# Spreading the gathered edge groups of a five-layer graph network: three in the tail steps in place of six

## The chip, the core and the metric

One core of one Trainium2 chip. The metric is the device time of one execution in microseconds (us). The kernel before takes 6477.07 us, the median of 3 runs (6475.02 to 6480.55).

## What is computed

A graph network of five layers over 12,500 nodes of 64 features and 200,000 edges sorted by destination, each with 32 attributes. Cut to what matters:

```python
for l in range(W1.shape[0]):
    h = _leaky(x @ W1[l] + b1[l]) @ W2[l] + b2[l]
    e = _leaky(edge_attr @ We1[l] + be1[l]) @ We2[l] + be2[l]
    msg = h[src] * e * dot_scale[l]
    agg = jax.ops.segment_sum(msg, dst, num_segments=n)
    out = x + agg * res_w[l]
    x = (out - mu) * jax.lax.rsqrt(var + LN_EPS) * ln_g[l] + ln_b[l]
```

A first layer norm with a ReLU stands ahead of the layers, and a residual sum behind them. All of it is float32.

## The kernel before, in words

A preparation sorts part of the edges into slots; then five layers follow. In each layer the edges go two ways. The first 101,376 (the nodes with most edges) are **slot groups**: 126 of them (`NB`), each of 8 tiles of 128 slots, whose source rows come as a plain block of `h_rows` and are picked by a product with a one-hot matrix. The other edges are **gathered groups**: 98 (`GA`), each of up to 1024 edges, whose source rows come one by one through indirect DMAs that GpSimd issues, up to 8 for a group (776 a layer: group 6 holds spilled edges and has 5, the last has 3). GpSimd issues them in order of the groups from the moment that the layer's `h` rows are stored (lines 807 to 818). It may be up to 9 groups ahead (`RING_SLOTS`): the source list of group k + 9 is loaded by SP once the message of group k is made (line 677).

The order of the other engines is written out by hand: `edge_steps` (line 439) unrolls `STEPS` = 132 steps per layer, 126 slot steps and 6 tail steps, and each engine has its own `step(s, part)`. Slot group s belongs to step s. Which step takes a gathered group is said by `a_before(s)` (line 96), the groups taken ahead of step s, and `a_at(s)` (line 100), the group of step s or none. `IN_LOOP` (line 90) groups are spread evenly over the 126 slot steps; the rest stand in the tail steps. A group that `a_at(s)` names is spread over three steps:

- In step s - 2, TensorE makes its hidden layer (`hidden_of`, line 976), ScalarE a tenth of it (line 1252) and VectorE the leaky result (line 1676).
- In step s - 1, TensorE makes the edge rows (`edge_out`, line 980), VectorE the one-hot of the window (line 1684) and the bias (line 1680).
- In step s, VectorE waits for the gathered rows and multiplies (the message, line 1764), TensorE sums the messages into two windows of 80 nodes (`window_sums`, line 1016), and VectorE adds them to the node state (line 1732).

A slot group does the same by lines 976, 980, 1676 and 1680, with a gathering product (line 1053), its message on line 1771, a wide one-hot (line 1684) and chunk sums (line 1029); a chunk is 14 slot groups, and the one-hot is from 360 wide in the first chunk to 48 in the last. VectorE's step begins with the gathered message, then the slot message. TensorE waits for the gathered message ahead of `edge_out` of the next group, and SP ahead of the source list and then the slot loads of step s + 3.

The nodes are 14 tiles of 896. A tile whose edges are all in is normalized and, but for the last layer, sent through the next layer's node products, in parts spread over the steps of a tile slot: 12 slots in the loop, 9 steps each, and two of 3 steps in the tail (`TAIL_SLOTS`, `TAIL_STEPS`). A planner on the device gives each tile the first slot by which its windows and chunks are in (lines 121 to 134 give the counts). In a tail slot the first step holds the centering (lines 832 and 833), the square (1196), the variance (838) and the root (1201); the second the reciprocal (1618), the norm (1623), the affine part (1289, in the last layer 1286) and the first node product (845); the third the second one, the leaky result (1613), the rows of `h` (860) and their bias (1646), in the last layer the residual sum (1816). The last tile follows the steps in two pieces (`pieces`).

The waits that order the tail on TensorE:

```python
if m is not None:
    pe.wait_ge(hid_acted[0], l * GA + m + 1)
    edge_out(hidden[:, 0, m % 2, :], e_ps).then_inc(e_ready, 1)
...
if now is not None and now != SPILL_AT:
    pe.wait_ge(hid_acted[0], l * GA + a_before(s + 3))
    window_sums(now)
```

In the layers, line numbers of helpers stand for several uses: line 980 is a group's `edge_out` and a slot group's.

Of the kernel before, what the change touches and what calls it, by code (L numbers as in the profile page):

```python
# [42 lines left out]
FIRST_SLOT = 2  # L43
TAIL_SLOTS = 2
TAIL_STEPS = 3
RECORD_BUFS = 6
NEAREST = 12582912.0

# [21 lines left out]
def build(nc, a, N, D, E, ED, L):  # L70
# [10 lines left out]
    GA = GR + 1  # L81
    BUCKETS = FW * SUB
    BG = BUCKETS // TPG
    NB = CHUNKS * BG
# [2 lines left out]
    DUMP = SPILL + GROUP  # L87
    SPILL_TILES = -(-SUBS * SPILL_CAP // TILE)
    STEPS = NB + TAIL_SLOTS * TAIL_STEPS
    IN_LOOP = GA - TAIL_SLOTS * TAIL_STEPS  # L90
    NCA = GR * TPG
    widths = chunk_widths(N, E)
    order = tile_order(NT)
# [1 line left out]

    def a_before(s):

        return -(-max(s, 0) * IN_LOOP // NB) if s <= NB else min(IN_LOOP + s - NB, GA)

    def a_at(s):  # L100
        return a_before(s) if 0 <= s < STEPS and a_before(s + 1) > a_before(s) else None
# [19 lines left out]
    def windows_before(s):  # L121

        k = a_before(s)
        return 2 * (k - (k > SPILL_AT))
# [8 lines left out]
    NS = TAIL0 + TAIL_SLOTS  # L133
    slot_steps = [SLOTS * (FIRST_SLOT + k) for k in range(TAIL0)] + [NB + TAIL_STEPS * k for k in range(TAIL_SLOTS)]

    assert D == 64 and ED == 32 and GB0 * GROUP == EPT * TILE and NB % SLOTS == 0 and BG % 2 == 0
    assert GA % 2 == 0 and BUCKETS % TPG == 0 and SUB * 2 == TPG and BG == NT
    assert all(t > 0 for t in real_tiles) and EPT % REC_TILES == 0 and SUBS == PHASES[-1][1]
    assert a_at(0) == 0 and a_before(BG) > SPILL_AT and SUBS * SPILL_CAP <= GROUP and max(widths) <= WMAX
    assert max(16 * TPG * L * (GA // RING_SLOTS + 1), NG * L * FW, NG * L * 32, ADDS * L) < 2 ** 15  # L140
    assert NT <= 32 and 2 * GR <= 256
# [6 lines left out]
    with ExitStack() as ctx:  # L148
# [6 lines left out]
        def sem(name):  # L155
            return ctx.enter_context(nc.semaphore(name))
# [123 lines left out]
        PAIR = D + REC  # L280
        assert RECORD_BUFS * HALF <= TPG * WMAX + HALF
        slot_records = x_packed[:, 0:RECORD_BUFS * HALF].rearrange("p (v t r) -> p v t r", v=RECORD_BUFS, r=D)
        paired = slot_records.rearrange("p v (j side) r -> p v j (side r)", side=2)
# [35 lines left out]
        record_sent = [sem(f"record_sent{v}") for v in range(2)]  # L319
        slots_landed = [sem(f"slots_landed{v}") for v in range(RECORD_BUFS)]  # L320
        rel_taken, turn_ready, turned_out, row_ready, hot_made = (
# [109 lines left out]
        def slot_at(i):  # L431

            if NB <= i < NB + TAIL_SLOTS * TAIL_STEPS:
                return TAIL0 + (i - NB) // TAIL_STEPS, "tail", (i - NB) % TAIL_STEPS
            if 0 <= i < NB and i // SLOTS >= FIRST_SLOT:
# [76 lines left out]
        def _(sp):  # L512
# [85 lines left out]
            def first():  # L598
# [7 lines left out]
                def fetch(p):  # L606
                    v = p % RECORD_BUFS
                    if p >= RECORD_BUFS:
                        sp.wait_ge(turn_ready, p - RECORD_BUFS + 1)
                        sp.wait_ge(rel_taken, p - RECORD_BUFS + 1)  # L610
                    sp.dma_start(slot_records[:, v, :, 0:REC],
                                 slots[p * GROUP:(p + 1) * GROUP, :].rearrange("(t q) r -> q t r", q=TILE)
                                 ).then_inc(slots_landed[v], 16)
# [1318 lines left out]
```

## Time and profile before

| | us |
|---|---|
| median of 3 runs | 6477.07 |
| lowest, highest | 6475.02, 6480.55 |
| the profiled execution's own time | 6486.53 |
| its span, first to last instruction | 6484.7 |
| mean granted TensorE clock, share of full speed | 0.886 |

The profile is of one execution. Engines: PE is TensorE's matmuls and PEld its weight loads, DVE is VectorE, ACT ScalarE, POOL GpSimd, SP the queue that issues most plain DMAs. Times in its rows are us from the span's start, unless ns is said; L12 is line 12 of the kernel. In a row of the timeline the first number is the start, the second how long it took, and the brackets hold how long the engine was idle before and what ended that. The ends of matmuls are modelled. "issue" is time in which an engine waited for nothing that the profile shows. Layers are counted from 1 here: layer 1 has its loop from 1244 to 2202 us, layer 2 from 2307 to 3264, layer 5 from 5492 to 6417.

### The profile page before, as it was taken

Reading aid. Unit: us, or ns where it says so; the run is one execution under the profiler, and the core shown is the slowest. Engines: PE = TensorE matmul, PEld = TensorE weight load, DVE = VectorE, ACT = ScalarE, POOL = GpSimd, SP = SyncE. Lnnn points to the kernel's source line nnn. Section 1 sums busy time; section 2 is a strip of 40 time slices with the busy share of each in tenths; the row PEclk is TensorE's granted clock in tenths of the full one; section 3 lists DMA queues with packets and bytes.
Section 4 is the critical chain, followed back from the end, with each engine's and each line's share of the span. In section 5 each row is a group of like instructions: output and inputs, shape, how many; then the busy total and the mean of one; then the engine's idle time right before and its main releaser. Section 6 shows DMA issues by size and latency. Waiting matters only on the chain.

```text
span 6484.7 us, 169144 instructions
## 1 busy us (share of the span) xinstructions
PE 5552.7 (86%) x63332; PEld 3637.9 (56%) x63333; DVE 5172.2 (80%) x7991; ACT 1136.5 (18%) x1726; POOL 4526.1 (70%) x4793
## 2 busy tenths in 40 slices
PE   6776899988888788988878898888898887888887
PEld 2222444456666555666645666655566664556665
DVE  8997644598888678888759888867888885998886
ACT  0000311111222211122211122221112222111111
POOL 5777777766777367777737777755777773777776
PEclk9998555699999789999979999988999997999997
DMA  3111299755566345556635555644555663556664
GB/s 138 26 26 44 60 245 244 196 139 141 144 151 162 100 123 135 154 144 162 160 79 136 145 150 150 163 119 111 132 154 146 154 166 76 138 150 155 160 176 112
DMA packets 733545, 886.20 MB, mean 137 GB/s; under 512 B 325488, under 2 KB 502976, under 8 KB 731568
## 3 DMA queue, kind: packets, MB, share of 16 engines
q1 hardware_dynamic: 568480, 703.64, 41.1%
q0 software_dynamic: 152144, 154.93, 11.3%
q10 hardware_dynamic: 12096, 16.53, 0.7%
q8 instruction: 530, 8.68, 0.6%
q14 instruction: 295, 2.42, 0.1%
HBM read 749.51 MB, written 125.06 MB: 135 GB/s over the span
## 4 chain that ended last, share of the span: by engine, by line
PE 59%; DVE 21%; issue 13%; DVEq 4%; ACT 2%; DMA 1%; POOL 0%; SPq 0%; ACTq 0%; POOLq 0%
PE bank L980 15%; PE bank L1029 10%; PE bank L1053 7%; PE bank L976 6%; PE bank L922 4%; PE bank L1016 4%; PE bank L879 3%; DVE arena L1764 3%; PE bank L860 2%; DVE arena L1676 2%; PE bank L845 2%; DVE arena L1422 2%; DVE arena L1684 2%; DVE x_packed L1684 2%; PE bank L901 2%
## 5 line engine op out<-in xcount | busy, mean ns | idle before, releaser
L793 POOL DMA_INDIRECT arena<-h_rows,src x3855 | 3673.0, 953 | 1588.7 <-issue 1252.5
L980 PEld LDWEIGHTS bank<-w2s,arena 128*128 128x128 f32 x8960 | 1154.8, 207 | 945.8 <-DVE arena L1764 600.7
L980 PE MATMUL bank<-w2s,arena 128*128 128x128 f32 x8960 | 1288.8, 299 | 393.6 <-DVE arena L1764 331.4
L780 POOL DMA_INDIRECT slots<-arena,slot_index x792 | 787.4, 994 | 267.2 <-issue 241.6
L1053 PEld LDWEIGHTS bank<-arena 112*64 112x64 f32 x20160 | 643.9, 138 | 288.5 <-issue 268.5
L1053 PE MATMUL bank<-arena 112*64 112x64 f32 x20160 | 729.5, 226 | 59.8 <-issue 54.3
L976 PE MATMUL bank<-x_packed,edge_w 64*128 64x512 f32 x1260 | 718.8, 651 | 1.3 <-DMA x_packed<-slot_attr 1.2
L1252 ACT ACTIVATE arena<-bank,tenth 128x512 f32<-128x512 f32 x490 | 335.5, 685 | 2159.5 <-PE bank L976 2159.5
L976 PE MATMUL bank<-nodes_state,edge_w 64*128 64x512 f32 x980 | 581.6, 675 | 113.0 <-DVE nodes_state L1745 65.6
L1684 DVE TENSOR_TENSOR arena<-bank,slot_rel 128x2880 f32<-128x2880 f32 (+8 forms) x315 | 592.4, 1881 | 51.0 <-issue 44.7
L1684 DVE TENSOR_TENSOR x_packed<-bank,slot_rel 128x2880 f32<-128x2880 f32 (+8 forms) x315 | 592.1, 1880 | 48.9 <-issue 42.3
L1252 ACT ACTIVATE x_packed<-bank,tenth 128x512 f32<-128x512 f32 x630 | 430.0, 683 | 683.3 <-PE bank L976 683.3
L1680 DVE TENSOR_TENSOR arena<-bank,b2s 128x512 f32<-128x512 f32 x630 | 433.0, 687 | 129.4 <-PE bank L980 126.2
L1676 DVE SCALAR_TENSOR_TENSOR arena<-bank,edge_w,arena 128x512 f32<-128x512 f32 x490 | 366.1, 747 | 210.1 <-ACT arena L1252 207.2
L1029 PE MATMUL bank<-arena 64*64 64x288 f32 (+8 forms) x10080 | 531.0, 350 | 0.0
L1029 PE MATMUL bank<-x_packed,arena 64*64 64x288 f32 (+8 forms) x10080 | 529.2, 349 | 0.0
L1676 DVE SCALAR_TENSOR_TENSOR arena<-bank,edge_w,x_packed 128x512 f32<-128x512 f32 x630 | 468.3, 743 | 17.6 <-ACT x_packed L1252 16.6
L1771 DVE TENSOR_TENSOR arena<-arena,bank 128x512 f32<-128x512 f32 x630 | 429.2, 681 | 28.0 <-PE bank L1053 25.6
L1732 DVE TENSOR_TENSOR nodes_state<-nodes_state,bank 64x80 f32 x970 | 227.2, 234 | 273.5 <-PE bank L1016 121.4
L1016 PE MATMUL bank<-arena 128*64 128x80 f32 x7760 | 410.5, 253 | 20.5 <-DVE arena L1676 13.6
L1684 DVE TENSOR_TENSOR arena<-bank,rel 128x640 f32<-128x640 f32 x485 | 396.8, 818 | 0.0
L1029 PEld LDWEIGHTS bank<-arena 64*64 64x64 f32 x10080 | 316.1, 138 | 130.4 <-issue 9.2
(198 smaller groups left out, 5702.0 us busy)
## 6 DMA issues: line engine op xcount, KB each, us to landing
arena<-slot_pick SPq DMA_DIRECT2D x630, 448.0 KB
arena<-h_rows SPq DMA_DIRECT2D x630, 224.0 KB
x_packed<-slot_attr SPq DMA_DIRECT2D x630, 128.0 KB
nodes_state<-attr_t SPq DMA_DIRECT2D x485, 128.0 KB
arena<-h_rows,src POOLq DMA_INDIRECT x3855
slot_pick<-arena SPq DMA_DIRECT2D x126, 448.0 KB
x_packed<-slots SPq DMA_DIRECT2D x127, 136.0 KB, 4.8
slots<-arena SPq DMA_DIRECT2D x9, 1904.0 KB, 22.2
```

Of the source, the lines that this page charges most:

```text
L780: pool.indirect_dma_start(slots, bass.IndirectOffsetOnAxis(ap=slot_index[:, t:t + 1], axis=0), records[:, v, j, :], None).then_inc(record_ ...
L793: pool.indirect_dma_start(to[0:n, at:at + D], None, table, bass.IndirectOffsetOnAxis(ap=index[0:n, t:t + 1], axis=0)).then_inc(landed(t), 16)
L976: return pe.matmul(hid_ps[k][:, :], edge_w[rows_of, 0:P], attributes, start=True, stop=True)
L980: mm = pe.matmul(to[:, j * P:(j + 1) * P], acts[:, j * TILE:(j + 1) * TILE], w2s[:, :], start=True, stop=True)
L1016: mm = pe.matmul(win_ps[side * D:(side + 1) * D, 0:WIN], msg[:, 0, at:at + D], pick[:, k % 2, side * TPH + j, :], start=(j == 0), stop=(j ...
L1029: mm = pe.matmul(sum_ps[half][side * D:(side + 1) * D, 0:w], msg[slots_of, 1, at:at + D], slot_places[i % 2][slots_of, k * w:(k + 1) * w], ...
L1053: mm = pe.matmul(slot_ps[half * D:(half + 1) * D, k * D:(k + 1) * D], source_pick[0:ROWS, i % 2, slot:slot + D], source_rows[0:ROWS, i % 2 ...
L1252: return act.activation(hid_tenth[k], hid_ps[k][:, :], ACT.Identity, scale=SLOPE, bias=tenth[:, :])
L1676: return dve.scalar_tensor_tensor(out, hid_ps[k][:, :], edge_w[:, 2 * P + D:2 * P + D + 1], hid_tenth[k], ALU.add, ALU.max)
L1680: return dve.tensor_tensor(out.rearrange("p (t f) -> p t f", f=D), of.rearrange("p (t f) -> p t f", f=D), b2s[:, :].unsqueeze(1).to_broadc ...
L1684: return dve.tensor_tensor(out, column_ps[:, 0:n].unsqueeze(1).to_broadcast((P, tiles, n)), where.unsqueeze(2).to_broadcast((P, tiles, n)) ...
L1771: dve.tensor_tensor(msg[:, 1, :], slot_e, slot_ps[:, :], ALU.mult).then_inc(slot_msg_ready, 1)
```

## The change

Three groups are left for the six tail steps, in steps 126, 128 and 130, in place of one in each; the other 95 (before 92) are spread evenly over the 126 slot steps. Nothing else changes.

```diff
+TAIL_GROUPS = 3
...
-    IN_LOOP = GA - TAIL_SLOTS * TAIL_STEPS
+    IN_LOOP = GA - TAIL_GROUPS
...
     def a_before(s):
 
-        return -(-max(s, 0) * IN_LOOP // NB) if s <= NB else min(IN_LOOP + s - NB, GA)
+        return -(-max(s, 0) * IN_LOOP // NB) if s <= NB else min(IN_LOOP + (s - NB + 1) // 2, GA)
```

## Rows read from the trace of the kernel before

**Rows 1.** The page: busy time of each engine; the chain that ended last, by engine

```profile
PE 5552.7 (86%) x63332; PEld 3637.9 (56%) x63333; DVE 5172.2 (80%) x7991; ACT 1136.5 (18%) x1726; POOL 4526.1 (70%) x4793
PE 59%; DVE 21%; issue 13%; DVEq 4%; ACT 2%; DMA 1%; POOL 0%; SPq 0%; ACTq 0%; POOLq 0%
```

**Rows 2.** Busy time by stretch: loop and tail of layer 2

```profile
core 0: us, PE busy (x) PEld busy (x) DVE busy (x) ACT busy (x) POOL busy (x), PEclk, DMA share, GB/s
2307.00:3264.00 957.00, 855.18 (x11929) 612.95 (x11930) 824.01 (x1146) 185.84 (x280) 725.19 (x761) 0.96 0.60 150
3264.00:3354.00 90.00, 58.39 (x278) 36.33 (x276) 38.20 (x65) 18.91 (x29) 2.82 (x4) 0.60 0.10 25
```

**Rows 3.** GpSimd's gathers, line 793, in layers 2 and 5: first and last start

```profile
L793 POOL DMA_INDIRECT arena<-h_rows,src x771: 909/952/1382, 2291.4 to 3266.7; - x193
...
L793 POOL DMA_INDIRECT arena<-h_rows,src x771: 912/952/1242, 5479.1 to 6453.0; - x193
...
  issue: 236.3, 775
```

**Rows 4.** Chain that ended last, start of layer 5: a gather's landing, the third message

```profile
5507.99 4.52 DMA arena<-h_rows,src
...
5512.60 0.70 DVE arena L1764
```

**Rows 5.** VectorE's slot messages, line 1771, in layer 2: first and last start

```profile
L1771 DVE TENSOR_TENSOR arena<-arena,bank x126: 676/681/692, 2307.6 to 3264.0; 128x512 f32<-128x512 f32 x126
```

**Rows 6.** Timeline, TensorE in loop steps at the end of layer 3

```profile
4314.27 2.05 PE L980 MATMUL bank<-w2s,arena 128*128 128x128 f32 x16
...
4316.25 0.78 PE L1016 MATMUL bank<-arena 128*64 128x80 f32 x16
...
4318.79 1.09 PE L976 MATMUL bank<-nodes_state,edge_w 64*128 64x512 f32 x2
...
4320.57 1.15 PE L980 MATMUL bank<-w2s,arena 128*128 128x128 f32 x8 [0.68 <-DVE arena L1771]
```

**Rows 7.** Timeline, start of layer 3: group 3's last gather, step 3's slot message

```profile
3392.94 0.95 POOL L793 DMA_INDIRECT arena<-h_rows,src  x1 [0.30 <-issue]
...
3394.72 0.68 DVE L1771 TENSOR_TENSOR arena<-arena,bank 128x512 f32<-128x512 f32 x1
```

**Rows 8.** Timeline, tail of layer 3: roots, reciprocals and what stands between

```profile
4340.00 0.63 ACT L1201 ACTIVATE std<-bank,eps 128x448 f32<-128x448 f32 x1 [2.08 <-PE bank L838]
...
4343.09 2.08 PE L980 MATMUL bank<-w2s,arena 128*128 128x128 f32 x8
...
4347.50 2.95 DVE L1618 RECIPROCAL rstd<-std 128x448 f32<-128x448 f32 x1
...
4359.67 3.15 PE L860 MATMUL bank<-node_w,y_act 128*112 128x64 f32 x16 [1.27 <-DVE y_act L1613]
...
4364.76 2.07 PE L980 MATMUL bank<-w2s,arena 128*128 128x128 f32 x8
...
4369.33 1.85 PE L832 MATMUL bank<-nodes_state,center 64*128 x2 [1.23 <-DVE nodes_state L1732]
...
4375.39 0.63 ACT L1201 ACTIVATE std<-bank,eps 128x448 f32<-128x448 f32 x1 [2.07 <-PE bank L838]
...
4378.39 1.34 PE L1016 MATMUL bank<-arena 128*64 128x80 f32 x16
...
4380.77 2.95 DVE L1618 RECIPROCAL rstd<-std 128x448 f32<-128x448 f32 x1
```

**Rows 9.** Timeline, layer 5: slot message of step 124, group messages, affine part, square

```profile
6412.36 0.68 DVE L1771 TENSOR_TENSOR arena<-arena,bank 128x512 f32<-128x512 f32 x1
...
6421.34 0.69 DVE L1764 TENSOR_TENSOR arena<-arena,bank 128x512 f32<-128x512 f32 x1
...
6469.17 0.76 ACT L1286 ACTIVATE final<-normed,ln_w 128x448 f32<-128x448 f32 x1 [8.22 <-DVE normed L1623]
...
6474.60 0.36 ACT L1196 ACTIVATE square<-bank 128x224 f32<-128x224 f32 x1 [4.67 <-PE bank L833]
```

## The prediction

> **What bounds the kernel now.** I read the page first. TensorE is busy 86% of the span and holds 59% of the chain that ended last, VectorE 80% and 21%, and GpSimd, which issues nothing but gathers in the layers, shows 70% [rows 1]. Those shares are means over a preparation and five layers, so I went on to the view by stretches. A layer has a loop of 126 steps and then a tail; the loop of layer 2 takes 957 us with TensorE busy 855 at a granted clock of 0.96, its tail 90 us with TensorE busy 58 at 0.60 [rows 2]. The loop is a tight cycle of TensorE and VectorE; the tail is a chain of hand-overs in which TensorE runs mostly at the lower level.
>
> Third, the gathers. In layer 2 the 776 gathers (771 and 5 of the spill group) start from 2291.4 to 3266.7, in layer 5 from 5479.1 to 6453.0; the idle time that the profile names in layer 5 is 236.3 us of "issue" in 775 pieces, 0.30 each, and no wait for a source list [rows 3]. So GpSimd isn't held back by the loop: it issues one gather every 1.257 us (973.9/775), 10.05 us a group, from the layer's start on, and the loop either keeps behind it or waits. Before, 92 groups in a 957 us loop ask for one per 10.4 us; after, 95 ask for one per 10.07. That is the margin that the change spends. A gather has landed 4.52 us after it started: in layer 5 VectorE's third message waited for exactly that one [rows 4].
>
> **The change part by part.** *(a) Three more groups in each loop.* Steps without a group fall from 34 to 31. The 126 slot messages of a layer give the step lengths [rows 5]. I sorted the 120 lengths of steps 4 to 123 of layer 2 by which of the steps s, s+1 and s+2 carries a group, with a level of its own for each chunk and each place in a tile slot (least squares): without a group in s a step is 0.77 us shorter, without one in s+1 0.90, without one in s+2 0.10; together 1.77 a group, 5.3 for three, with a standard error of 1.2 on the three. The rows of one step agree: with a second edge product L980 takes 2.05 in place of 1.15, the window product L1016 0.78, and half of the pair L976 0.55, in all 2.2 us of TensorE, of which a little hides [rows 6]. Ends: 0, where all of it falls into time in which TensorE waits for VectorE, and 2.8, what a group costs in the tail (c). I take 5.3 a layer, since the fit is on these very steps. In layer 5 it costs nothing, since (d) is later than it.
>
> *(b) A wait at the start of layers 2 to 4.* The first four groups move to steps 0 to 3; before, step 3 had none and group 3 stood in step 4. Layer 3's gathers are one group per 10.05 us from 3354.0; group 3's last one started at 3392.94, so its rows are there 4.52 us later [rows 4], at 3397.5. Step 3's slot message began at 3394.72, the group's message has to stand 0.6 ahead of it, at 3394.1 [rows 7]. So step 3 now waits 3.3 us (2.8 to 3.3 in layers 2 to 4, worked out alike); I take 3.0. Ends: 0, if later steps take it up, and 3.3. What is queued behind it: on VectorE the slot message, the one-hots and the biases of that step; TensorE waits for both messages ahead of L980; SP waits for the message ahead of the next source list and then the slot loads. They all slip, hence the full 3.0. Layer 1 starts with its groups gathered far ahead, and pays nothing.
>
> *(c) The tail, layers 1 to 4.* Steps 126, 128 and 130 keep a group, 127, 129 and 131 lose theirs; with each go one L976, one L980, one L1016, two window adds, a message and its biases, and on SP a 4 KB source load and a 128 KB attribute load, which SP now issues in the loop among loads that run two steps ahead, at no cost. What lies on the path is read from layer 3 [rows 8]. From the first root's end (4340.63) to the reciprocal (4347.50) are 6.87 us: L976, L980, L1016 and the adds. What stays is one L980 of 2.08, then its bias and the hand-overs, for which I leave 1.35, in all 3.4: 3.45 saved. From the end of L860 (4362.82) to the centering L832 (4369.33) are 6.5; one L980 of 2.07 and some 1.45 of register reads and waiting stay: 3.0 saved. From the second root's end (4376.02) to its reciprocal (4380.77) are 4.75; L1016 of 1.34, its adds of 1.04 and 0.4 stay, the L980 ahead of it goes: 1.95 saved. Step 128 hides its L980 behind the wait for the leaky result, and step 131 its window product behind ScalarE's bias: nothing. In all 8.4 us a tail, 2.8 a group. Ends: 5.0, where these products ran at the higher level [rows 6], and 10.5, with hand-overs that go too.
>
> *(d) Layer 5.* Its loop is shorter, its gathers are as slow, so they become the bound. Group 94 is taken in step 124 now. Its last gather is the 757th, which starts at 5479.1 + 756 x 1.257 = 6429.1 and lands at 6433.6; step 124's slot message now stands at 6412.4 [rows 9], and (a) and (b) put it off by some 8 us: about 13 short. So step 124 waits. Then group 95, in step 126, lands at 6443.7 (the 765th), about when the two steps between, 9.0 us before [rows 9], get there. Before, step 126's message began at 6421.34 [rows 9]: the tail begins 22.4 us later. It is shorter by the 8.4 of (c), and by one thing more: before, the last window is added in step 131, ahead of the last tile, whose first square began at 6474.60, though ScalarE was free from 6469.93 [rows 9]; now that window goes in step 130, and 4.7 us go. 22.4 - 13.1 = 9.3 us later. Ends: 5 and 13, by the same ends for the tail.
> The Trainium skill (DMA: Bandwidth & Descriptors, Anatomy of one DMA — SWDGE path) gives such a transfer about 2.0 us and its bytes at 436 GB/s, for these 32 KB some 2.1 us. The trace shows 4.52 [rows 4], so the measurement decides; by the page layer 5 and the three waits of (b) would each be 2.4 us shorter, and the whole sum -4 in place of +6.
>
> *(e)* The planner's counts change with the groups (line 134's steps see more windows), but worked through with the reference's destinations all 13 tiles keep their slots, 12 and 13 in the tail: nothing.
>
> The sum: -4 x 8.4 + 4 x 5.3 + 3 x 3.0 + 9.3 = +5.9 us. The profiled execution took 6486.53 (span 6484.7), 9.5 above the median of 6477.07; it would be 6492.4, and the median 6483. A change of 0.2%, 13 us, is about what a measurement of this kernel can tell from none.
>
> **The rivals.** *Slower, the loop:* a group costs as much in a loop step as in the tail, 2.8. For it: VectorE is as full as TensorE there, with one message, a one-hot, a leaky, a bias and two adds a group. Then the move gains nothing in layers 1 to 4 and only the waits are left: 5.9 + 4 x 3 x 1.03 = +18, 6495. It decides from 2.4 us a group on, where 13 us are reached. *Slower, the clock:* the tail has fewer products, and what still runs at the higher level there falls to the lower one, as between one loop step and the tail: L980 1.15 to 2.08, L1016 0.78 to 1.34 [rows 6, 8]. One of each on the path is 1.5 us a tail; with as much again for the node products, not all of it on the path, I take 2.5: +12.5, in all +18, 6495. Against it: the granted clock of the tail, 0.60, is near 0.5 already.
> The Trainium skill (TensorE: Matmul & The Clock Gate, What's actually happening) says that the throttled state is the default and activity releases it, which speaks for this second rival; the trace agrees in kind, with 0.96 in the loop and 0.60 in the tail [rows 2].
> *Faster:* the moved groups fit into the 102 us that TensorE isn't busy in a loop and cost nothing: 5.9 - 21.2 = -15, 6462. Against it: the fit's 1.77 is over four standard errors from 0. *The gathers land sooner,* by two of GpSimd's pitches, 2.5 us: the three waits of (b) and the one of (d) shrink by so much, 5.9 - 10 = -4, 6473, no change. Against it: the one landing that a wait shows [rows 4]. *Nothing moves:* something else, such as the last tile, sets every layer's end: 6477. Against it: the tail's steps are in the chain of each layer.
>
> **How the numbers follow.** Forecast 0.50 (its own range, by the ends of (c) and the error of (a), 6473 to 6490), the dear loop 0.17, the clock 0.10, the free loop 0.16, early landings 0.04, nothing 0.03. The two slower ones make 0.27; of the forecast's share I give 0.02 to each side. So faster 0.18, same 0.53, slower 0.29. From 6461, the free loop, to 6498, both slower ones with their bounds, 8 in 10 is held.
>
> **What would show it.** In the profile after: loops of layers 1 to 4 of about 962 to 965 us; step 3's message waiting some 3 us for "DMA arena<-h_rows,src" in layers 2 to 4; tails of 82 us in place of 90; in layer 5 many such waits from about group 80 on, the last message of a loop step at 6434 plus what layers 1 to 4 shift, gathers that end as long after the layer's start as now, and 50 us from group 95's message to the end of the span, where 63.4 stand now from step 126's message. I am wrong if the loops lengthen by over 9 us or under 2, if layer 5 shows no waits for gathers, or if the tails shrink by less than 5.

## The result, and the profile after

The changed kernel takes 6456.88 us, the median of 7 runs (6448.29 to 6464.62), against 6480.55 for the kernel before, run beside it (7 runs, 6475.02 to 6497.47). The ratio is 0.996, its 95% interval 0.9949 to 0.9971: faster by 0.4%. The forecast was 6483, 6461 to 6498; the time lies 4 us below that range.

The traced execution of the changed kernel took 6457.48 (span 6455.7), 29.0 less than the traced one of before. To see where, both spans were cut at each layer's first gather and at its first and last slot message (steps 0 and 125):

| stage, us | before | after | difference | forecast |
|---|---|---|---|---|
| up to layer 1's first slot message | 1244.6 | 1242.0 | -2.6 | 0 |
| loops of layers 1 to 4 | 3826.4 | 3835.6 | +9.2 | +21.2, and +9.0 of waits |
| tails of layers 1 to 4 | 358.8 | 318.4 | -40.4 | -33.6 |
| from first gather to first slot message, layers 2 to 4 | 49.3 | 48.9 | -0.4 | 0 |
| layer 5, first gather to the end | 1005.6 | 1010.9 | +5.3 | +9.3 |

The page of the changed kernel, busy time and the chain by engine:

```profile
PE 5500.8 (85%) x63332; PEld 3612.2 (56%) x63333; DVE 5171.0 (80%) x7991; ACT 1134.5 (18%) x1726; POOL 4527.6 (70%) x4793
PE 50%; DVE 18%; issue 14%; POOL 12%; DVEq 3%; ACT 2%; DMA 1%; ACTq 0%; SPq 0%; POOLq 0%
```

The instruction counts are those of [rows 1], and yet TensorE is busy 52 us less: how long a product takes goes with the granted clock, and products moved out of the tails, where it is about 0.6, into the loops, where it is 0.96. GpSimd is new in the chain, with 12%. Busy time by stretch, loop and tail of layer 2, then of layer 5, columns as in [rows 2]:

```profile
2296.89:3255.39 958.50, 857.16 (x12010) 615.65 (x12011) 832.79 (x1164) 187.63 (x282) 726.54 (x762) 0.97 0.62 150
3255.39:3335.84 80.45, 47.10 (x199) 29.05 (x197) 28.36 (x47) 16.83 (x26) 1.26 (x3) 0.53 0.08 22
...
5459.45:6405.25 945.80, 819.28 (x11787) 589.77 (x11788) 817.11 (x1141) 159.83 (x251) 716.46 (x753) 0.96 0.63 154
6405.25:6455.71 50.46, 28.50 (x136) 16.23 (x135) 23.47 (x34) 7.67 (x14) 11.36 (x12) 0.56 0.12 32
```

From the first slot message to the last, layer 2's loop grew by 2.1 us, from 956.4 to 958.5, though it holds three more groups, and TensorE's busy time in it by 2.0; its granted clock is 0.97, before 0.96 (the 957.00 of [rows 2] is a window in whole us). The tail lost 9.5 us, and its clock fell from 0.60 to 0.53.

**The wait at step 3.** VectorE's messages of layer 3 wait for gathered rows once, for 0.2 us. GpSimd's and VectorE's timelines there:

```profile
3374.80 0.95 POOL L794 DMA_INDIRECT arena<-h_rows,src  x1 [0.30 <-issue]
```

```profile
3374.07 3.16 DVE L1685 TENSOR_TENSOR x_packed<-bank,slot_rel 128x2880 f32<-128x2880 f32 x1
3377.41 0.69 DVE L1765 TENSOR_TENSOR arena<-arena,bank 128x512 f32<-128x512 f32 x1 [0.18 <-DMA arena<-h_rows,src]
```

Group 3's last gather starts 38.96 us after the layer's first, as before [rows 7], and its message stands 2.61 us later: the rows were there after 2.6, not 4.52. VectorE's one-hot ended at 3377.23, so they were 0.18 late. VectorE was ready 41.39 us after the layer's first gather, 1.3 later than the 40.1 that the reckoning had. Layers 2 and 4 show no such wait.

**The tail.** Layer 3's tail by its landmarks, timelines of ScalarE, VectorE and TensorE, to be held against [rows 8] (lines after the added one are numbered one higher):

```profile
4325.09 0.63 ACT L1202 ACTIVATE std<-bank,eps 128x448 f32<-128x448 f32 x1 [2.07 <-PE bank L839]
...
4353.11 0.63 ACT L1202 ACTIVATE std<-bank,eps 128x448 f32<-128x448 f32 x1 [2.07 <-PE bank L839]
```

```profile
4328.55 2.94 DVE L1619 RECIPROCAL rstd<-std 128x448 f32<-128x448 f32 x1
...
4356.45 2.95 DVE L1619 RECIPROCAL rstd<-std 128x448 f32<-128x448 f32 x1
```

```profile
4316.25 1.34 PE L1017 MATMUL bank<-arena 128*64 128x80 f32 x16 [1.56 <-DVE arena L1677]
4319.03 1.85 PE L833 MATMUL bank<-nodes_state,center 64*128 x2 [1.44 <-DVE nodes_state L1733]
...
4337.69 1.33 PE L1017 MATMUL bank<-arena 128*64 128x80 f32 x16 [1.90 <-DVE arena L1677]
4338.95 1.86 PE L846 MATMUL bank<-nodes_state,node_w 64*128 x2
4342.06 3.24 PE L861 MATMUL bank<-node_w,y_act 128*112 128x64 f32 x16 [1.25 <-ACT y_sum L1208]
4345.09 2.02 PE L981 MATMUL bank<-w2s,arena 128*128 128x128 f32 x8
4347.05 1.86 PE L833 MATMUL bank<-nodes_state,center 64*128 x2
```

The same window products, centering and node products in the trace of before:

```profile
4332.28 0.77 PE L1016 MATMUL bank<-arena 128*64 128x80 f32 x16 [0.48 <-DVE arena L1676]
4334.90 1.01 PE L832 MATMUL bank<-nodes_state,center 64*128 x2 [1.85 <-DVE nodes_state L1732]
...
4356.65 0.77 PE L1016 MATMUL bank<-arena 128*64 128x80 f32 x16
4357.39 1.01 PE L845 MATMUL bank<-nodes_state,node_w 64*128 x2
```

From step 125's slot message (4310.07 after, 4324.98 before) on, the 9.4 us come out piece by piece. To the first root's end 15.65 in both: the products left out there are paid for by L1017 and the centering at the lower level, 1.34 and 1.85 for 0.77 and 1.01. From there to the reciprocal 2.83, before 6.87: -4.04. To the end of the node products L861 16.75, before 15.32: +1.43, which is L1017 and L846 at 1.33 and 1.86 for 0.77 and 1.01. To the centering 1.75, before 6.51: -4.76. To the second root's end 6.69 in both. To its reciprocal 2.71, before 4.75: -2.04. From there to the next layer's first gather 33.8 in both.

**Layer 5.** The gathers of line 794 from layer 5's start on, what GpSimd waited for and who waited for the gathers:

```profile
L794 POOL DMA_INDIRECT arena<-h_rows,src x771: 905/952/1407, 5444.8 to 6419.2; - x193
...
  issue: 236.2, 775
...
who waited for it (us, times):
  DVE arena L1765: 21.4, 10
```

And the chain that ended last, ahead of step 124:

```profile
6394.12 0.95 POOL arena L794
6395.06 0.30 issue
6395.37 2.62 DMA arena<-h_rows,src
6398.04 0.04 issue
6398.09 0.70 DVE arena L1765
```

The gathers take 974.4 us from first to last start, as before (973.9, [rows 3]); now the messages wait for them. One of the ten waits, 3.2 us, is that of the layer's third message, which waits as long in the kernel before [rows 4]; the other nine, 18.2 us, come from group 76 on. The chain runs back along GpSimd's issues: that is the 12%.

### The profile page after: what moved, and what is told of

Read it like the earlier page. It is cut to its first block, busy times and chain, and to the rows that moved or that the text cites. A ratio compares the mean times of both kernels' runs of the same rounds, so it can differ in the third digit from the quotient of the medians.

```text
span 6455.7 us, 169151 instructions
## 1 busy us (share of the span) xinstructions
PE 5500.8 (85%) x63332; PEld 3612.2 (56%) x63333; DVE 5171.0 (80%) x7991; ACT 1134.5 (18%) x1726; POOL 4527.6 (70%) x4793
## 4 chain that ended last, share of the span: by engine, by line
PE 50%; DVE 18%; issue 14%; POOL 12%; DVEq 3%; ACT 2%; DMA 1%; ACTq 0%; SPq 0%; POOLq 0%
PE bank L981 12%; POOL arena L794 12%; PE bank L1030 8%; PE bank L1054 5%; PE bank L977 5%; PE bank L923 4%; PE bank L880 3%; PE bank L1017 3%; PE bank L861 2%; DVE arena L1765 2%; PE bank L846 2%; DVE arena L1423 2%; DVE arena L1677 2%; PE bank L902 2%; DVE arena L1432 2%
## 5 line engine op out<-in xcount | busy, mean ns | idle before, releaser
L981 PE MATMUL bank<-w2s,arena 128*128 128x128 f32 x8960 | 1271.3, 298 | 412.5 <-DVE arena L1765 363.5
L977 PE MATMUL bank<-nodes_state,edge_w 64*128 64x512 f32 x980 | 568.6, 661 | 105.5 <-DVE nodes_state L1746 66.6
L1685 DVE TENSOR_TENSOR x_packed<-bank,slot_rel 128x2880 f32<-128x2880 f32 (+8 forms) x315 | 592.4, 1881 | 49.3 <-issue 42.7
L1017 PE MATMUL bank<-arena 128*64 128x80 f32 x7760 | 405.2, 251 | 35.7 <-DVE arena L1677 29.4
L1017 PEld LDWEIGHTS bank<-arena 128*64 128x64 f32 x7760 | 323.5, 146 | 119.3 <-DVE arena L1677 41.5
```

Source lines behind the costliest of these rows:

```text
L977: return pe.matmul(hid_ps[k][:, :], edge_w[rows_of, 0:P], attributes, start=True, stop=True)
L981: mm = pe.matmul(to[:, j * P:(j + 1) * P], acts[:, j * TILE:(j + 1) * TILE], w2s[:, :], start=True, stop=True)
L1017: mm = pe.matmul(win_ps[side * D:(side + 1) * D, 0:WIN], msg[:, 0, at:at + D], pick[:, k % 2, side * TPH + j, :], start=(j == 0), stop=(j ...
L1685: return dve.tensor_tensor(out, column_ps[:, 0:n].unsqueeze(1).to_broadcast((P, tiles, n)), where.unsqueeze(2).to_broadcast((P, tiles, n)) ...
```

## The experiments

**Where the empty steps lie.** The changed loop holds 95 groups and 31 empty steps. A phase shifts all empty steps by some places and leaves the counts as they are.

```diff
+PHASE = 63
...
-        return -(-max(s, 0) * IN_LOOP // NB) if s <= NB else min(IN_LOOP + (s - NB + 1) // 2, GA)
+        return -(-(s * IN_LOOP - PHASE) // NB) if 0 < s <= NB else 0 if s <= 0 else min(IN_LOOP + (s - NB + 1) // 2, GA)
```

> 95 groups in the loop as in the changed kernel, but the pattern is put off by half a group, so that the steps without a group fall beside other tile parts and chunk ends. The loop is read from the slot message of step 0 to that of step 125, as the mean of layers 1 to 4: 956.6 us before, 958.9 changed. Theory P (a group costs about 1.8 us in a loop step, as the fit had it, and the changed kernel's pattern happens to fall well): the loop moves by 2 us or more, towards 962. Theory C (a group costs only some 0.8 us in a loop step, wherever it stands): the loop stays within 1 us of 958.9.

The same phase with the 92 groups and six tail groups of before:

```diff
-TAIL_GROUPS = 3
+TAIL_GROUPS = 6
+PHASE = 63
...
+        return -(-(s * IN_LOOP - PHASE) // NB) if 0 < s <= NB else 0 if s <= 0 else min(IN_LOOP + s - NB, GA)
```

> 92 groups in the loop and six in the tail as before, with the pattern put off by half a group. Theory P: the loops of layers 1 to 4 leave 956.6 us by 2 us or more, either way. Theory C: within 1 us of 956.6. The tails and the last layer stay as before under both: about 90 us from the slot message of step 125 to the next layer's first gather.

Busy time by stretch, the loop of layer 2, first of 95 groups, then of 92, both at the phase of 63:

```profile
2311.45:3276.30 964.85, 862.85 (x11992) 620.10 (x11992) 831.51 (x1162) 187.74 (x283) 726.58 (x764) 0.96 0.62 149
```

```profile
2299.73:3253.42 953.69, 849.70 (x11916) 608.11 (x11916) 823.53 (x1144) 186.59 (x280) 722.62 (x759) 0.97 0.62 150
```

Mean loops of layers 1 to 4: 964.3 with 95 groups and 954.5 with 92, where the unshifted pair has 958.9 and 956.6. So the first loop moved by 5.4 us and the second by 2.1 the other way, both as Theory P has it, the second just beyond its bound of 2. The difference of three groups is 9.8 at one phase and 2.3 at the other. The whole took 6494.59 and 6468.86, one run each, beside 6486.24 for the kernel before. So no fixed price of a group holds; the place of the empty steps moves the loop as well.

Two more phases of each: the diffs are those above with PHASE 31 and 94 (95 groups), 31 and 90 (92 groups).

> 95 groups in the loop, three in every other tail step, the pattern put off by a quarter of a group. With the next three runs it tells the price of a group from that of TensorE's clock: loops of layers 1 to 4 (slot message of step 0 to that of step 125) and the granted clock in them were so far 956.6 us at 0.963 (before), 958.9 at 0.966 (changed), 964.3 at 0.956 and 954.5 at 0.966 (both put off by half a group, with 95 and 92). Theory K: a loop takes 956.6 + 1.8 x (groups - 92) + 0.7 us for each 0.001 by which the granted clock is under 0.963, within 2 us; that is, the fit's price of a group was right, and the changed kernel gained about 3 us a loop because its pattern of empty steps let the clock fall less often. Theory C: the price is 0.8 or less and the clock follows the length: at the same clock 92 and 95 groups differ by under 2.5 us.

> As the run before, with 95 groups put off by three quarters of a group. Theory K: the same formula, within 2 us; Theory C: no more than 2.5 us above the 92-group loops of the same clock.

> 92 groups in the loop and six in the tail as before, put off by a quarter of a group. Theory K: the formula with 92 groups: 956.6 us at a clock of 0.963, 0.7 us more for each 0.001 less. Theory C: the same length as a 95-group loop of the same clock, within 2.5 us.

> 92 groups in the loop and six in the tail as before, put off by about three quarters of a group. Theory K: the formula with 92 groups, within 2 us. Theory C: the same length as a 95-group loop of the same clock, within 2.5 us.

| groups in the loop, phase | loop, mean of layers 1 to 4 | granted clock in it | loop and tail |
|---|---|---|---|
| 92, 0 (before) | 956.6 | 0.963 | 1046.3 |
| 92, 31 | 963.0 | 0.957 | 1053.3 |
| 92, 63 | 954.5 | 0.967 | 1045.1 |
| 92, 90 | 956.3 | 0.962 | 1047.8 |
| 95, 0 (the change) | 958.9 | 0.966 | 1038.5 |
| 95, 31 | 967.6 | 0.956 | 1051.3 |
| 95, 63 | 964.3 | 0.956 | 1047.9 |
| 95, 94 | 960.4 | 0.965 | 1043.2 |

(The tail is needed here, since with a phase group 94 stands in step 125.) The four whole times were 6504.86, 6476.35, 6500.47 and 6478.24, one run each, against 6480.74 for before. Theory K's formula, given each run's own clock, has 967.3, 960.7, 961.0 and 957.2 for the four mean loops; the third, at 963.0, is 2.1 off, just beyond its 2 us, and the others are within 1. Theory C fails: at almost the same clock, 0.966 and 0.967, the loops of 95 groups at phase 0 and of 92 at phase 63 are 4.4 apart, not under 2.5. Over the 40 loops of the changed kernel, the kernel before and the experiments up to here, least squares give 956.9 us at 92 groups and a granted clock of 0.963, 1.29 a group more and 0.78 for each 0.001 that the clock is lower, with 1.2 left over. Each shifted phase was run once, and whole times of one program spread by 10 to 30 us here, so the table shows that the place matters, not its last microsecond.

That the clock lengthens the loop, rather than more waiting, is seen inside one program. Layers 2 and 3 of the run with 95 groups and phase 31 issue the same instructions; busy time by stretch of their loops:

```profile
2306.14:3267.97 961.83, 859.88 (x11990) 617.80 (x11990) 832.02 (x1161) 187.40 (x282) 728.30 (x763) 0.96 0.61 150
3367.62:4339.13 971.51, 869.15 (x11990) 624.08 (x11990) 832.49 (x1162) 187.37 (x282) 727.65 (x764) 0.95 0.61 148
```

Layer 3's loop is 9.7 us longer; 9.3 of it is TensorE's own busy time on as many matmuls, VectorE's differs by 0.5. Its groups by line, the edge products in layer 2 and then in layer 3, show where:

```profile
L982 PE MATMUL bank<-w2s,arena 128*128 128x128 f32 x1752 | 245.7, 296 | 76.2 <-DVE arena L1766 70.9 <-issue 2.3 <-DVE arena L1773 2.2
...
L982 PE MATMUL bank<-w2s,arena 128*128 128x128 f32 x1752 | 250.5, 300 | 75.9 <-DVE arena L1766 70.3 <-issue 2.8 <-DVE arena L1773 2.2
```

The idle time ahead of them is the same, 76.2 and 75.9; the products are longer. How a stretch at the lower level begins is seen in the changed kernel's layer 3, steps 47 and 48, TensorE and then VectorE:

```profile
3736.74 1.90 PE L1030 MATMUL bank<-x_packed,arena 64*64 64x248 f32 x32
...
3744.86 1.72 PE L981 MATMUL bank<-w2s,arena 128*128 128x128 f32 x8 [2.99 <-DVE arena L1772]
3746.51 2.75 PE L1030 MATMUL bank<-arena 64*64 64x248 f32 x28
```

```profile
3738.47 2.95 DVE L1619 RECIPROCAL rstd<-std 128x448 f32<-128x448 f32 x1
3741.46 2.23 DVE L1685 TENSOR_TENSOR arena<-bank,slot_rel 128x1984 f32<-128x1984 f32 x1
3743.60 0.61 DVE L1624 TENSOR_TENSOR normed<-bank,rstd 128x448 f32<-128x448 f32 x1
3744.13 0.68 DVE L1772 TENSOR_TENSOR arena<-arena,bank 128x512 f32<-128x512 f32 x1
```

A tile's reciprocal and norm put off the slot message, TensorE idles for 2.99 us, and behind that 28 chunk sums take 2.75 where 32 took 1.90: the granted clock is 0.5 from about 3745.3 on. The reciprocal stands in the third of a tile slot's nine steps. But the same place has the same fall in the kernel before:

```profile
3761.98 1.65 PE L980 MATMUL bank<-w2s,arena 128*128 128x128 f32 x8 [2.62 <-DVE arena L1771]
3763.56 3.03 PE L1029 MATMUL bank<-arena 64*64 64x248 f32 x32
```

So this fall doesn't tell the two kernels apart. The loops of layers 1 to 4 hold 44 reciprocals, and in both kernels the clock falls within 12 us of the start of every one. What differs is the number of falls elsewhere in these four loops, counted in the granted clock of all thirteen traces of this case: 14 in the changed kernel and 19 in the kernel before; 13 to 16 in the six traces whose loops have a clock of 0.966 or more, 19 to 21 in the three at 0.962 to 0.965, 24 to 28 in the four at 0.954 to 0.957. What starts those, and how the place of the groups brings them about, is not shown: no run changed one wait of TensorE alone, so the cause of the falls stays open.

**The tail's three groups one after the other**, in steps 126, 127 and 128.

```diff
-        return -(-max(s, 0) * IN_LOOP // NB) if s <= NB else min(IN_LOOP + (s - NB + 1) // 2, GA)
+        return -(-max(s, 0) * IN_LOOP // NB) if s <= NB else min(IN_LOOP + s - NB, GA)
```

> 95 groups in the loop as in the changed kernel, but the three in the tail stand in steps 126, 127 and 128, and 129 to 131 hold none. The changed kernel's tail, from the slot message of step 125 to the next layer's first gather, is 79.5 us (mean of layers 1 to 4; 89.7 before). Theory W (what counts is which hand-overs a group's three parts stand in): the second tile slot is free of groups and gives its 2.0 us product and its window back, the first one pays some of it: tails of about 75 to 76 us, and in all 12 to 18 us less than the changed kernel, though the last layer waits 2 us more for its gathers. Theory N (only the number of groups in the tail counts): tails within 1.5 us of 79.5, and in all no difference.

Tails of 78.1 us (79.6 in the changed kernel) and loops of 956.7. 6444.77, the median of 4 (6435.04 to 6445.54); ratio to before 0.9939 (0.992 to 0.9957). The tail gains 1.5 us, which is not the 75 to 76 of Theory W and just at the bound of Theory N. The trace is 11.9 us shorter than the changed kernel's, but 8.9 of that lies in the loops, whose steps are the same, so it can't be put down to this edit; and the ratios of the two kernels to before, 0.9939 and 0.996, have intervals that overlap. Layer 5 takes 1007.4, with 22.4 us of waits for gathers, like the changed kernel's 1010.9 and 21.4.

**Layer 5 as before**, 92 groups in its loop and six in its tail, layers 1 to 4 as changed.

```diff
+LAST_TAIL_GROUPS = 6
...
+        in_loop = GA - in_tail[0]
...
+                in_tail[0] = LAST_TAIL_GROUPS if last else TAIL_GROUPS
```

> The changed schedule in layers 1 to 4, the schedule of before (92 and six) in layer 5 alone. From its first gather to the end, layer 5 takes 1005.6 us before and 1010.9 changed. Theory G (the gathers bound the changed layer 5): no waits of the message for gathers from group 76 on, 1005.6 us within 1, and so some 5 us less than the changed kernel in all. Theory L (the longer loop, not the gathers, makes layer 5 longer): then the loop's part of it comes back too, and the two can't be told apart here but by the waits, which must be gone while the time stays above 1008.

6447.64, the median of 4 (6429.4 to 6450.13; the trace is of the lowest); ratio 0.995 (0.9933 to 0.9967). Layer 5 takes 997.3. VectorE's group messages in layer 5 wait for these:

```profile
  DMA arena<-h_rows,src: 9.3, 5
```

Two of the five, 1.5 us, are at the layer's start, and three, 7.8 us, at groups 93, 95 and 96 in the tail steps. So neither theory holds as it was put: the waits are not gone, and the time is well under the 1005.6 of before. In whole time this kernel is not told from the changed one, whose ratio was 0.996.

**The changed kernel again, both edits together, and no group in the tail.** The second has layer 5 as before and the tail's groups in steps 126 to 128; the third has 98 groups in the loops of layers 1 to 4 (TAIL_GROUPS = 0) and layer 5 as before.

> The changed kernel once more, beside the next two on one chip. Loops of layers 1 to 4 by the line drawn through the ten profiles so far, 956.9 + 1.29 x (groups - 92) + 0.78 us for each 0.001 of granted clock under 0.963: if the low price of its pattern belongs to the pattern, the clock is 0.965 to 0.968 again and the mean loop 957 to 960 us; if it was chance, the clock is as before, 0.963 or less, and the loop 961 or more.

> 95 groups in the loops of layers 1 to 4 with the three others in steps 126, 127 and 128, and the schedule of before (92 and six) in layer 5. If the two savings add, tails are 78 us as in the run with steps 126 to 128, layer 5 takes 997 to 1000 us from its first gather without waits of its last 20 groups longer than 10 us in all, and the whole is 8 to 14 us under the changed kernel. If the layer-5 part is only the clock's chance, it is within 4 us of the run with steps 126 to 128 alone.

> All 98 groups in the loops of layers 1 to 4, none in their tails, and 92 and six in layer 5. The line gives loops of 956.9 + 7.7 = 964.6 us at a clock of 0.963, with 0.78 us less or more for each 0.001 of clock over or under it; within 3 us, if a group's price at one clock holds outside 92 to 95. Tails: three groups gave 10.1 us back, six give 18 to 20 if the rest of them stands on the path like the first three: 70 to 72 us. A sum of 1034 to 1037 a layer, like the changed kernel's 1038, or up to 4 us less. If instead the last three groups cost the tail little, it is 75 or more and the whole is slower than the changed kernel.

| | median, us (runs) | ratio to before (95%) | loop | tail | layer 5 |
|---|---|---|---|---|---|
| changed, again | 6454.01 (5) | 0.9954 (0.9941 to 0.9967) | 958.1 | 80.9 | 1011.3 |
| both edits | 6441.7 (6) | 0.9929 (0.9916 to 0.9942) | 957.3 | 78.3 | 999.9 |
| none in the tail | 6477.97 (12) | 0.9995 (0.9986 to 1.0005) | 978.0 | 66.7 | 999.7 |

Both edits together, 6426.85 to 6442.79, lie below every run of the changed kernel in that comparison (6452.24 to 6464.91): this is the best version found, 12.3 us under the change, within the 8 to 14 that were expected of two savings that add. From the run with steps 126 to 128 alone (6444.77) its whole time is not told apart; the layer-5 part shows in layer 5, 999.9 for 1007.4. Five traces of four kernels with the changed loop in layers 1 to 4 have means of 956.7 to 958.9, so its short loops belong to the pattern. The third, layer 2 by stretch:

```profile
2310.76:3290.12 979.36, 869.66 (x12082) 626.43 (x12082) 839.13 (x1181) 188.28 (x284) 727.86 (x763) 0.95 0.61 147
3290.12:3356.50 66.38, 36.20 (x124) 20.74 (x124) 19.32 (x30) 15.69 (x24) 0.00 (x0) 0.54 0.08 22
```

On the mean of layers 1 to 4 the tail is 12.9 us shorter than in the changed kernel's trace and the loop 19.1 longer, and the gain is gone. The tail's gain is beyond the 70 to 72 us that were expected; the loop took it back. At its clock of 0.9542 the line above gives 971.5, and 978.0 was measured: beyond 95 the line doesn't hold. Why is open; the gathers are not the reason, since in these four loops one message waits for them, for 0.2 us.

## Why the prediction was wrong

**(a), the failed step.** The loops grew by 9.2 us in place of 21.2, 2.3 each in place of 5.3. The fit took a level for each chunk and each place in a tile slot and held it fixed while three groups were added. But the change spreads all 95 groups anew, and where the empty steps then fall moves the clock's share, and with it every product; for that the sum had no term. By the line through the 40 loops, three groups cost 3.9 us at an equal clock, and the clock's rise from 0.9625 before to 0.9662 gives 2.9 of it back; that leaves 1.0, where 2.3 was measured. Averaged over four placements the loops are 957.6 and 962.8, 5.2 apart, so the 1.77 a group fits a mean over placements, as far as four of each can tell, which lie 8 to 9 us apart among themselves; it did not fit this pair, and the fit's standard error of 1.2 knew nothing of placements. Loop and tail together, the same averages are 1048.1 and 1045.2: -2.9 a layer, where (a) and (c) made -3.1. This pair has -7.8. The rival of the free loop, with 16%, came nearest to the time (6462), but by luck, since a group is not free: 1.29 at an equal clock, and 9.8 for three at another phase. The rival of the dear loop, 2.8 a group, isn't met here, but at the phase of 63 it is (3.3), and from 95 to 98 groups a group costs over 6.

**(b), failed.** 0.2 us in place of 9.0. The landing of 4.52 was one row, of layer 5's third message, and was carried over to step 3 of layers 2 to 4; there it was 2.61. Layer 5's third message waits as long again in the changed kernel, so the row was no freak, but one row is not the range: from a gather's start to the message that waited for it, the waits of layer 5 show 2.45 to 5.37. Of the 3.3 that the reckoning had for layer 3, the quicker landing took 1.9, and 1.3 went because VectorE reached the step later, with the added group's work ahead of it. The Trainium skill (DMA: Bandwidth & Descriptors, Anatomy of one DMA — SWDGE path), by whose figures such a transfer would take an estimated 2.1, was nearer to the shortest of these than the row that I set against it; over the whole range the measurements decide, and they lie above it.

**(c), right in its places, mis-sized.** -40.4 in place of -33.6, 10.1 a tail for 8.4. The three savings in layer 3 are 4.04, 4.76 and 2.04 for 3.45, 3.0 and 1.95. The second is the miss: I kept 1.45 for register reads and waiting behind L980, and they lie beside it; the centering starts as soon as the product ends. The clock's rival came true in its mechanism as well: L1017 and the products behind it fell to the lower level in two places of layer 3's tail, 1.43 us in the open in the one and some 1.4 in the other (0.57 and 0.84), where it stood against products that had gone. That is 2.8 in this tail, for which the rival had 2.5, and I had not put it into the sum. It is as much in layer 4, but 1.5 in layer 2 and 0.8 in layer 1, where the kernel before ran some of these products at the lower level already. The Trainium skill (TensorE: Matmul & The Clock Gate, What's actually happening) has the throttled state as the default, which activity releases; the tail's 0.53 for 0.60 agrees in kind.

**(d), right in its mechanism, its tail mis-sized.** Gathers bind layer 5, from group 76 on in place of 80; their pitch didn't change. Group 95's message comes 963.9 us after the layer's first gather, 21.7 later than that of step 126 before, forecast 22.4; from it (6408.74) to the end are 47.0, forecast 50. So most of the 4.0 that was missed lies in the tail, whose saving (d) took from (c). The size of the difference also depends on the trace of before: its layer 5 took 1005.6, the three later programs with the same steps there 997.3, 999.9 and 999.7. Against the mean of those the layers with 95 groups (1010.9, 1011.3, and 1007.4 with the tail in sequence) are 10.9 longer; that this is near the forecast 9.3 is in part luck. With 92 groups some messages of the tail steps wait for gathers too, 7.8 us in the run above, so the layer was near that bound before.

**(e)** held: the reciprocals of the tiles stand in the same eleven steps of every loop in all thirteen traces, with two more in every tail's slots, and the heads of layers 2 to 4 differ by 0.4 in sum.

Of the whole miss, 34.8 us between the traces, (a) is 12.0, (b) with the heads of the layers 9.4, (c) 6.8, (d) 4.0, and 2.6 lie ahead of layer 1's first slot message, where nothing was changed and the thirteen traces differ by 13.5 among themselves.

## What to carry to other kernels

Work that is spread evenly over a loop falls into a pattern with the loop's other periods; a price per piece that is fitted on one pattern came out here near the mean over four patterns, and its range has to hold what another pattern does to the clock, here 954.5 to 963.0 us for the same 92 groups. Try the phase for itself: it costs one constant. Here, though, no shifted phase was shown to beat the change: of the four with 95 groups the changed kernel's own has the shortest loop. And before work is moved to the front in all stages, see whether one of them (here the last layer, bound by its gathers) is better left as it was: in the traces that was worth 10.9 us of layer 5.

## What was not expected of the hardware

A loop's length went with the granted clock at 0.78 us for each 0.001, down to two layers of one program with the same instructions: 961.8 at 0.961 and 971.5 at 0.951. The clock's share went with where groups stood among the steps of a loop, not with the number of groups alone: 95 groups at phase 0 had 0.966, 92 groups at phase 31 had 0.957. From a gather's start to the message that waited for it took 2.45 to 5.37 us in one layer, with the same issue pitch of 1.257.
